# Products of zeros between the heads of a first softmax pass, and a deeper buffer in the last experts

### Which function is being tuned?

```python
qk = jnp.einsum('bhqd,bhkd->bhqk', Q, K)               # 16 heads of 8 columns, 256 x 512 each
scores = qk / math.sqrt(dk)
mean_sim = scores.mean(axis=(-2, -1))
max_sim = scores.max(axis=-1).mean(axis=-1)
probs = jax.nn.softmax(scores, axis=-1)                # first pass: only its variance is used
entropy_proxy = jnp.var(probs, axis=-1, ddof=1).mean(axis=-1)
feats = jnp.stack([mean_sim, max_sim, entropy_proxy], axis=-1)
hidden = jax.nn.gelu(_linear(feats, w1, b1), approximate=False)
hidden = jax.nn.gelu(_linear(hidden, w2, b2), approximate=False)
t = jnp.exp(jnp.clip(_linear(hidden, w3, b3), LOG_T_MIN, LOG_T_MAX))[..., None]
attn = jax.nn.softmax(qk / (2.0 * t), axis=-1)         # second pass
out = jnp.einsum('bhqk,bhkd->bhqd', attn, V)
...
def _swiglu(x, w1, w2, w3):                            # last experts: 8 routed and one shared
    return jax.nn.silu(x @ w1) * (x @ w3) @ w2
```

### What does the change do?

Products of zeros are issued behind each head's work in the first pass, and around the two gelus of the first group. Part of the values product moves in between the steps of the second group's network. In the last experts a fourth buffer for hidden rows is used, with the fourth bank of PSUM for the up products, and the down products use other banks.

```diff
+WARM = (11, 4, 4, 2, 4, 2, 2, 11, 7, 6, 7, 4, 4, 4, 4, 4)
...
+    def warm(h):
+
+        if h == CT_STEP + 1:
+            pe.wait_ge(s["ct_out"], 1)
+        if h == V_STEP + 1:
+            pe.wait_ge(s["v_out"], 1)
+        if h == V_STEP + 3:
+            pe.wait_ge(s["k_whole"], QUADS - 1)
+        bank = 7 if h <= CT_STEP else 6 if h <= V_STEP or h > V_STEP + 2 else 5
+        keep_busy(nc, t, WARM[h], bank)
...
         if h == GH + 3:
 
+            keep_busy(nc, t, 4, 6)
             temperature2(0)
+            keep_busy(nc, t, 3, 6)
             temperature3(0)
         if LAG <= h < H0 - 1:
             score2(h - LAG)
+        warm(h)
 
     g = ALONE
     maxima_transpose(1)
     values(0, range(1))
     temperature1(1)
     score2_pair(g)
+    values(0, range(1, 2))
     temperature2(1)
+    values(0, range(2, KT))
     temperature3(1)
 
     score2(g + 2)
     values1(0)
-    values(0, range(1, KT))
     score2(g + 3)
...
-NHID = 3
-DOWN1_BANKS = (3, 4, 5, 7)
+NHID, NSILU = 4, 3
+DOWN1_BANKS = (4, 5, 7, 6)
...
     def down(e):
         pe.wait_ge(s["hid_ready"], e + 1)
+        if e == DOWN1_BANKS.index(6):
+            pe.wait_ge(s["shifted1"], 1)
...
-    up(0)
-    up(1)
+    for e in range(NHID - 1):
+        up(e)
     for e in range(NE1):
-        if e + 2 < NE1:
-            up(e + 2)
+        if e + NHID - 1 < NE1:
+            up(e + NHID - 1)
         down(e)
```

More of the change, by code:

```diff
@@ L1673, in experts1_scalar @@
         act.wait_ge(s["u_mm"], e + 1)
-        if e >= NHID:
-            act.wait_ge(s["hid_ready"], e - NHID + 1)
-        nc.scalar.activation(t["hid"][NHID + e % NHID], ps[:, e % NHID, 0:SQ], ACT.Silu).then_inc(s["silu"], 1)
+        if e >= NSILU:
+            act.wait_ge(s["hid_ready"], e - NSILU + 1)
+        nc.scalar.activation(t["hid"][NHID + e % NSILU], ps[:, e % NHID, 0:SQ], ACT.Silu).then_inc(s["silu"], 1)
 def experts1_vector(dve, st, nc, t, s):
@@ L1692, in hidden @@
             dve.wait_ge(s["z_mm"], e - NHID + 1)
-        nc.vector.tensor_tensor(t["hid"][e % NHID], t["hid"][NHID + e % NHID], ps[:, e % NHID, SQ:2 * SQ], ALU.mult).then_inc(s["hid_ready"], 1)
+        nc.vector.tensor_tensor(t["hid"][e % NHID], t["hid"][NHID + e % NSILU], ps[:, e % NHID, SQ:2 * SQ], ALU.mult).then_inc(s["hid_ready"], 1)
     def add(e):
```

### What does the profiler show before the change?

How to read it: one execution, slowest core, us unless ns; L and a number is a source line. 1 busy time by engine, 2 the same in 40 slices (tenths; PEclk the granted TensorE clock), 3 DMA queues, 4 the chain that set the end, 5 groups by cost and what they waited for, 6 DMA issues and landing times.

```text
span 194.3 us, 2984 instructions; the slowest of 8 cores (190.3 to 194.3 us)
## 1 busy us (share of the span) xinstructions
PE 171.8 (88%) x1065; PEld 118.3 (61%) x1065; DVE 115.3 (59%) x307; ACT 115.8 (60%) x218; POOL 44.0 (23%) x49
## 2 busy tenths in 40 slices
PE   7966999757458999998999999999899999999793
PEld 2413354335236555564999998688777676646692
DVE  0499987899993220029331415497866757373884
ACT  3429795877896865946636366647776565415530
POOL 4022582489933000000384411000000000000000
PEclk9996555555555555999999999999999999999998
DMA  6869900000000600037650000025200000000000
GB/s 131 245 156 317 366 24 0 2 5 0 0 0 3 241 2 3 0 116 273 144 108 0 0 0 3 3 54 135 54 3 0 0 3 0 0 3 2 0 0 27
DMA packets 4118, 11.78 MB, mean 61 GB/s; under 512 B 488, under 2 KB 1800, under 8 KB 3464
## 3 DMA queue, kind: packets, MB, share of 16 engines
q1 hardware_dynamic: 3816, 10.80, 19.1%
q10 hardware_dynamic: 288, 0.80, 1.6%
HBM read 9.09 MB, written 0.13 MB: 47 GB/s over the span
## 4 chain that ended last, share of the span: by engine, by line
PE 64%; DVE 13%; ACT 12%; DMA 4%; issue 4%; POOL 1%; ACTq 0%; DVEq 0%; POOLq 0%
PE ps L105 16%; PE ps L1110 7%; PE ps L1372 6%; PE ps L662 6%; ACT e1all L852 4%; PE ps L1349 4%; DMA queries<-in_queries 4%; PE ps L574 4%; PE ps L624 4%; PE ps L116 4%; DVE minv L994 2%; PE ps L538 2%; PE ps L1336 2%; DVE bst L1034 2%; PE ps L1337 1%
## 5 line engine op out<-in xcount | busy, mean ns | idle before, releaser
L574 PE MATMUL ps<-K,Q 24*128 24x512 f32 x32 | 17.7, 672 | 8.3 <-ACT e1all L852 7.2
L852 ACT ACTIVATE e1all<-ps,minv 128x512 f32<-128x512 f32 x32 | 20.2, 691 | 6.7 <-DVE minv L994 6.5
L105 PE MATMUL ps<-XnTp,W1p 128*128 128x256 f32 x150 | 22.0, 291 | 0.6 <-ACT XnTp L1139 0.5
L1438 ACT ACTIVATE e1all<-e1all,mn 128x768 f32<-128x768 f32 x16 | 15.0, 937 | 11.5 <-DVE mn L1529 11.3
L1034 DVE BATCH_NORM_STATS2 bst<-e1all 128x6 f32<-128x512 f32 x32 | 20.5, 681 | 1.2 <-ACT e1all L852 1.1
L994 DVE TENSOR_REDUCE minv<-ps 128x2 f32<-128x1024 f32 x16 | 19.3, 1219 | 2.6 <-PE ps L574 2.6
L116 PE MATMUL ps<-zeros 128*128 128x512 bf16 x75 | 19.8, 412 | 1.2 <-DVE zeros L953 1.2
L105 PEld LDWEIGHTS ps<-XnTp,W1p 128*128 128x128 f32 x150 | 18.9, 189 | 1.7 <-ACT XnTp L1139 1.0
L1145 ACT ACTIVATE e1all<-ps,late 128x256 f32<-128x256 f32 x32 | 12.5, 472 | 10.1 <-PE ps L105 10.1
L574 PEld LDWEIGHTS ps<-K,Q 24*128 24x128 f32 x32 | 7.3, 291 | 16.6 <-ACT e1all L852 11.6
L438 POOL TENSOR_TENSOR W1p<-W1raw,W1p 128x512 fp32r<-128x512 f32 (+1 forms) x10 | 15.5, 1545 | 0.8
(11 more groups left out here) (221 smaller groups left out, 322.8 us busy)
## 6 DMA issues: line engine op xcount, KB each, us to landing
W1raw<-in_eW SPq DMA_DIRECT2D x2, 1024.0 KB, 17.3
W<-in_eW SPq DMA_DIRECT2D x2, 1024.0 KB, 13.7
W1raw<-in_up SPq DMA_DIRECT2D x1, 1152.0 KB, 6.1
e1all<-in_wod SPq DMA_DIRECT2D x1, 832.0 KB, 9.6
e2all<-in_wqkv SPq DMA_DIRECT2D x1, 768.0 KB, 11.6
Kc<-e2all SPq DMA_DIRECT2D x2, 384.0 KB, 4.4
keys<-in_keys ACTq DMA_DIRECT2D x1, 516.5 KB, 6.2
Kc<-Kc SPq DMA_DIRECT2D x1, 384.0 KB, 3.9
```

The source lines that it names most:

```text
L105: mm = nc.tensor.matmul(out, lhsT(i), rhs(j), start=(n == 0), stop=(n == len(PASSES) - 1))
L574: mm = nc.tensor.matmul(ps[:, 2 * (h % 2) + q, :], t["Q1"][base:base + ROWS, quad, q * P:(q + 1) * P], t["K1"][base:base + ROWS, quad, :], ...
L852: a = nc.scalar.activation(t["e1"][h % NE1ST][:, q, :], ps[:, 2 * (h % 2) + q, :], ACT.Exp, scale=-1.0, bias=t["minv"][h // GH][:, h % SID ...
L1438: nc.scalar.activation(e, e, ACT.Exp, scale=-1.0, bias=t["mn"][:, u % 2:u % 2 + 1], accum_out=t["den1"][:, u:u + 1]).then_inc(s["e_ready"], 1)
```

### How fast was the old version?

| what | before |
|---|---|
| median time | 196.58 us |
| time of the profiled execution | 196.12 us |
| its span, slowest core (core 4) | 194.3 us |
| spans of the 8 cores | 190.3 to 194.3 us |
| mean granted clock of TensorE, per core | 0.838 to 0.866 |
| TensorE (PE) busy | 171.8 us (88%) |
| VectorE (DVE) busy | 115.3 us (59%) |
| ScalarE (ACT) busy | 115.8 us (60%) |
| chain that ended last | PE 64%, DVE 13%, ACT 12%, DMA 4%, issue 4%, POOL 1% |

### What did the forecast say?

The prediction took VectorE to bound the first pass and TensorE at half clock the second. Gains of 4.8 (second pass), 1.5 (network), 2.5 (first pass) and 0.4 us (tail), together 9.2, gave 187.4 us, range 184.3 to 192.0.

### Did it help?

New time over old: 1.033, so slower.

The changed kernel takes 201.41 us (median of four runs, 201.31 to 202.51; one more took 202.88); the kernel before takes 196.17 us (four runs, 194.4 to 197.48). The ratio is 1.033, with a 95% interval of 1.024 to 1.042: slower, where 187.4 us had been forecast. Some executions are slow ones, over 1.5% longer than the fastest of the same kernel or with one die's cores over 1% longer at a lower clock, and the ratios are of fast ones alone, so they are not the quotients of the medians (here 1.027); the profiled execution of the changed kernel counts as slow, but the spans and clocks of its cores lie within those of the fast ones. In the profiled execution the slowest core (core 3) has a span of 199.6 us, against 194.3 us before. The mean granted clock of TensorE rose, from 0.838 to 0.866 before to 0.906 to 0.939, and the kernel became slower all the same.

The account below looks back on a forecast made before the run.

Parts of the forecast that it names:

- The eleven zero products behind the first head fill the idle time in which the clock fell, so I expect it to stay up.: First pass: zero products fill TensorE's idle time, so its clock, at 0.50 until about 77 us before, stays up.
- TensorE has half of its time free even at half clock, so they delay nothing.: First pass: four zero products per head, 0.22 us each at full clock, 0.9 us together, fit into TensorE's free time.
- The slower case: First pass: clock falls on some core, 87 zero products cost 38 us against 15 free; about 205 us, chance 0.09.
- The network's gain of 1.5 us: Second group's network: small products no longer at half clock, and values products in its gaps, give about 1.5 us.
- The 4.8 us from the second pass at full clock: From 62.6 to 77 us: full clock could halve 14.4 us, but ScalarE bounds it; about a third goes, 4.8 us.
- The first pass's 2.5 us: First pass: some 2.5 us gained from VectorE's short waits for scores, an estimate.
- The tail's 0.4 us: Last experts: the fourth hidden buffer takes one expert's up products out of the tail, about 0.4 us.

### Why was the prediction wrong?

**The main cause.** The changed kernel is 3.3% slower because TensorE's clock, which the early zero products had held at full, falls to half at 50 us, and two other parts of the change are dear at half clock. TensorE waits 2.47 us, from 47.6 to 50.1 us, for ScalarE's first exponential of the second pass, which has the two gelus of the first group's network, two table loads and the exponentials of two heads of the first pass ahead of it. First part: the sixteen zero products behind heads 12 to 15 then take 7.16 us instead of about 3.5. They stand in TensorE's queue ahead of the next scores, so a head takes 3.8 us instead of 2.4, and the second network (the products that turn the statistics of the last eight heads into temperatures, opened by a transpose of the row maxima) begins 3.8 us later (median of the cores). With these sixteen alone left out the kernel took 197.64 us, a ratio of 1.012. Second part: the values product of the first four heads, moved in front of the network's last product. At half clock it delays that product: on the two cores whose clock stayed down, the network took 6.9 us from its transpose to its last product, against 5.3 before; on the other six, whose clock had come back, 4.0 to 4.6. Behind the network TensorE then has nothing to do for 1.46 us on those six, loses the clock again, and all cores need 24.6 us (median) from there to the output product of the attention instead of 21.1. With this part alone undone the kernel took 197.61 us, 1.013. With both undone it took 194.29 us, 0.991: each is worth 2%, and they add. With the whole change kept, and more zero products in three idle times of TensorE, the kernel took 193.75 us, and 190.11 us in the one run of ten in which all eight cores kept the clock: so it is the falls of the clock that make the two parts dear. What brings about the second fall stays open: with the values product back in its place, and no idle time above 0.35 us, the clock still fell behind the network on seven cores, only for a shorter time.

**"The eleven zero products behind the first head fill the idle time in which the clock fell, so I expect it to stay up."** The first half held: from 15 to 16 us TensorE is busy for the whole microsecond and the clock stays at 1.00. The conclusion, that the clock then stays up, is the step that failed: it was at half again from 50 us. The prediction looked at the one idle time in which the clock had fallen, not at the later ones. The trace of the kernel before had one of 1.67 us in front of the second head's scores of the second pass; it cost nothing there, since the clock was already down. The faster first pass makes it longer (2.47 us), for TensorE is done with the scores ahead of it 2.0 us earlier (47.6 us instead of 49.6) and ScalarE's exponential starts only 1.2 us earlier (48.89 instead of 50.08). The Trainium skill's page "TensorE: Matmul & The Clock Gate", section "HAM oscillation — how this bites in real kernels", tells of a kernel whose waits between bursts of products let the clock fall again and again; the falls here, behind waits of 2.47 us and 1.46 us, agree with it in kind, though these are waits for ScalarE and those of the page are for DMA.

**"TensorE has half of its time free even at half clock, so they delay nothing."** The prediction read this from 50 to 55 us, where TensorE was busy 2.46 of 5 us, and it is wrong for just those heads, 12 to 15. The 2.46 us held score products of the two passes that overlapped, six in 1.2 us. With the zero products between them these run one after the other, 2.0 us at the same half clock, and with 1.82 us of zero products a head takes 3.82 us, which is the distance that the trace shows. With the zero products behind the last four heads left out, the scores overlapped in 1.2 us again, at half clock. At full clock, with zero products also in the first idle time, the same sequence took 2.23 us a head, less than the 2.4 us of before: the sentence needs the full clock. The price of a zero product at half clock was estimated rightly in the case for a slower time, 0.44 us; measured 0.45 (1.82 us for four). The Trainium skill's page "TensorE: Matmul & The Clock Gate", section "Wait — 56ns, not 53.3ns?", gives 426.7 and 215.7 ns from start to start for products of 512 columns; the trace, with 0.45 and 0.22 us, agrees with it within some per cent.

**The slower case** (the clock falls all the same, about 205 us, a chance of 9%) named the right mechanism. It happened on all eight cores, but with only sixteen of the zero products behind the fall, not 87. With the wait of 1.67 us already in the trace, its chance was too small.

**The network's gain of 1.5 us** had the wrong sign for its main part: the values product in the gaps was taken to be free. With the zero products behind the last four heads left out, and the clock at half, it added 2.5 us from the transpose that opens the second network to the network's last product (7.8 against 5.3 us). With the clock at full, in the run with three idle times filled, that stretch took 4.3 us, a gain of 1.0.

**The 4.8 us from the second pass at full clock** were right in mechanism and did not come, as the clock was down again for most of that pass. Their size was read from one core. The slowest core before, with 24.0 us from the network's last product to the output product, had got its clock back at 77 us; six other cores had it back by 69 us and took 20.5 to 21.6 us. With the clock up throughout, in the run with three idle times filled, it is 18.4 us, 5.6 less than those 24.0.

**The first pass's 2.5 us** were nearly right: with the zero products behind the last four heads left out, the transpose behind the pass comes 2.0 us earlier than before the change. In the changed kernel this gain is used up: the transpose comes at 61.1 us, against 57.3 before.

**The tail's 0.4 us** were right in sign and small in size: from the output product of the first attention to the end it is 107.05 us instead of 107.75, on every core within 0.1.

On the slowest cores the sum is: up to the network's last product 4.3 us lost (62.60 to 66.86), from there to the output product 1.7 us (24.0 to 25.7), in the tail 0.7 us won; 5.3 us, as the spans show (194.3 to 199.6).

### What carries over to other kernels?

Zero products that hold the clock are cheap only as long as they hold it: list every idle time of TensorE from the place where they begin to the place where the work no longer needs them, also those that cost nothing today because the clock is already down, and price the products at half clock for what comes after the first one that is not filled. Look also at which products overlapped before: a busy share counts overlapped work once, and products put in between can part it, as they did with the scores here. In the queue, such products belong behind work that has slack, and not in front of the product that opens the next stage. Work moved out of a waiting stretch opens an idle time where it stood; look at what was hidden there.

### What did the runs show of the hardware?

TensorE can be busy by the profile and not get its clock back. In the changed kernel cores 2 and 7 ran at 0.50 from 49 to 87 us, with TensorE busy 4.7 to 5.0 of each 5 us from 50 us on; core 3 ran at half clock from 71 to 88 us with 5.00 of 5 us in most of it. The products there are mostly scores of 24 or 25 rows and values products of 32 columns. The other way round, the clock can fall without a long wait: with the values product put back, on seven cores, with no idle time above 0.35 us in the 3 us ahead; and with three idle times filled, cores 0 and 3 did the same work from 60 to 65 us, both busy 4.73 of 5 us, and then at 65 us one lost its clock and the other kept it. What decides between them these runs do not show, and no experiment here changed the shape of the products. So the cores of one execution differ by some 4 us (from the second network's last product to the output product, 18.4 against 23.0 us in that run; 20.5 against 24.0 in the kernel before), and the slowest of eight cores sets the time.
